# Router attention in pieces inside the second feed-forward stage, and the normalised end of attention on three engines

### What is the reference?

```python
x = x + _L1_gnn_ref(_layernorm(x), edge_index, ...)     # its end: (out - mu) / sqrt(var + EPS) * gamma + beta
...
h = (x_flat @ W_gat).reshape(M, HEADS, NUM_EXPERTS)
e = leaky_relu(a_src[src] + a_dst[dst], negative_slope=0.2)
e_max = segment_max(e, dst)
ee = exp(e - e_max[dst])
denom = segment_sum(ee, dst)
agg = segment_sum(h[src] * (ee / (denom[dst] + 1e-16))[:, :, None], dst)
scores = _layernorm(agg, ln_gamma, ln_beta).reshape(M, HEADS, NUM_EXPERTS).mean(1)
topk_s, topk_i = top_k(scores, TOP_K)
w = softmax(topk_s)
for ei in range(NUM_EXPERTS):
    g = where(topk_i == ei, w, 0.0).sum(-1)
    hh = gelu(x @ W1[ei] + b1[ei])
    out = out + g[..., None] * (hh @ W2[ei] + b2[ei])
```

### What does the change do?

The router's edge sums become pieces. The class `EdgeSums` cuts the 1,024 columns into 22 pieces of 41 and a rest of 122. Step 3 and each later step of the feed-forward stage takes one piece: VectorE does its maxima after the second expert, ScalarE its exponentials after the third, VectorE its sums after the fourth, and the sums are stored. Each piece carries on from the last one's edge values, so the long passes and two of the three carries over partitions are gone; the maxima are now taken after the slope. The rest of 122 columns, one join over the partitions and the 98 fetches follow in `finish`. The normalised end of attention gets a function of its own: GpSimd adds the bias and beta, ScalarE applies mean and deviation, VectorE does the rest, and four pairs are under way at once. Constants that nothing uses are dropped.

```diff
+class EdgeSums:
+    G, LAG = 41, 3
+    def __init__(self, nc, K, c, cols, H, F, table, sorted_keys, start, count, adn, fill, rsum, arena):
...
+        self.NG = NCH - self.LAG
+        self.REST = cols - self.NG * self.G
+        assert self.REST >= self.G and self.NG % 2 == 0
...
+    def span(self, g):
+        return (g * self.G, self.G if g < self.NG else self.REST)
+    def fetch(self, pool):
+        nc, G = self.nc, self.G
+        nc.gpsimd.indirect_dma_start(self.began[:, :], None, self.table,
+                                     bass.IndirectOffsetOnAxis(ap=self.head0[:, 0:1], axis=0)).then_inc(self.began_in, 16)
+        for b in range(NB):
+            nc.gpsimd.indirect_dma_start(self.fill, bass.IndirectOffsetOnAxis(ap=self.starti[:, b:b + 1], axis=0),
+                                         self.adn[:, b, :], None, bounds_check=P * self.cols - 1, oob_is_err=False)\
+                .then_inc(self.placed, 16)
+        for g in range(self.NG + 1):
+            col, n = self.span(g)
+            if g >= 2:
+                pool.wait_ge(self.rows_in[g % 2], 16 * G * (g // 2))
+            for u in range(col, col + n):
+                nc.gpsimd.indirect_dma_start(self.rows[:, u, :], None, self.table,
+                                             bass.IndirectOffsetOnAxis(ap=self.src[:, u:u + 1], axis=0))\
+                    .then_inc(self.rows_in[g % 2], 16)
+    def load(self, sp, g, col, n):
+        if isinstance(g, int) and g == 0:
+            sp.wait_ge(self.placed, 16 * NB)
+        else:
+            sp.wait_ge(self.diff_ready, g)
+        sp.dma_start(self.ad[:, 0:n, :], self.fill.rearrange("(p c) w -> p c w", p=P)[:, bass.ds(col, n), :])\
+          .then_inc(self.ad_in, 16)
+    def store(self, sp, g, col, n):
+        sp.wait_ge(self.piece_done, g + 1)
+        sp.dma_start(self.rsum.rearrange("(p c) w -> p c w", p=P)[:, bass.ds(col, n), :],
+                     self.rows[:, bass.ds(col, n), :]).then_inc(self.kept, 16)
+    def weigh(self, act, g, n):
+        act.wait_ge(self.diff_ready, g + 1)
+        self.nc.scalar.activation(self.diff[:, :, 0:n, :], self.diff[:, :, 0:n, :], ACT.Exp).then_inc(self.exp_ready, 1)
+    HIGHS, SUMS = 11, 3
+    def highs(self, dve, g, col, n, landed):
+        nc, H, W, X = self.nc, self.H, self.W, self.X
+        tt, ts, scan = nc.vector.tensor_tensor, nc.vector.tensor_scalar, nc.vector.tensor_tensor_scan
+        link = Link(dve, self.piece, g * (self.HIGHS + self.SUMS))
+        ad, score, fade = self.ad[:, 0:n, :], self.diff[:, 0, 0:n, :], self.diff[:, 1, 0:n, :]
+        first, inner, low = self.first[:, bass.ds(col, n)], self.inner[:, 0:n], self.low[:, 0:n]
+        high = lambda a, b: self.rows[:, bass.ds(col + a, b - a), W:X]
+        edge, began = self.edge[:, W:X], self.began[:, W:X]
+        ts(low, first, LOW, None, ALU.mult)
+        link(ts(inner, first, -1.0, 1.0, ALU.mult, ALU.add))
+        dve.wait_ge(self.began_in, 16)
+        dve.wait_ge(self.ad_in, g * 16 + 16)
+        for h in range(H):
+            m = scan(ad[:, :, h], inner, ad[:, :, h], began[:, h:h + 1], ALU.mult, ALU.add)
+        link(m)
+        dve.wait_ge(*landed)
+        link(tt(score, self.rows[:, bass.ds(col, n), 0:H], ad, ALU.add))
+        link(nc.vector.scalar_tensor_tensor(out=score, in0=score, scalar=SLOPE, in1=score, op0=ALU.mult, op1=ALU.max))
+        for h in range(H):
+            m = scan(high(0, n)[:, :, h], low, score[:, :, h], edge[:, h:h + 1], ALU.add, ALU.max)
+        link(m)
+        link(tt(fade[:, 1:n, :], high(0, n - 1), high(1, n), ALU.subtract))
+        link(tt(fade[:, 0:1, :], edge.unsqueeze(1), high(0, 1), ALU.subtract))
+        link(tt(fade, fade, low.unsqueeze(2).to_broadcast([P, n, H]), ALU.add))
+        link(tt(score, score, high(0, n), ALU.subtract))
+        link(nc.vector.tensor_copy(edge.unsqueeze(1), high(n - 1, n)))
+        link(nc.vector.tensor_copy(began, ad[:, n - 1, :]))
+        dve.sem_inc(self.diff_ready, 1)
+        assert link.n == self.HIGHS
+    def sums(self, dve, g, col, n):
+        nc, H, W, D = self.nc, self.H, self.W, self.D
+        link = Link(dve, self.piece, g * (self.HIGHS + self.SUMS) + self.HIGHS)
+        weight, fade = self.diff[:, 0, 0:n, :], self.diff[:, 1, 0:n, :]
+        rows = lambda a, b, c, d: self.rows[:, bass.ds(col + a, b - a), c:d]
+        msg = rows(0, n, H, W).rearrange("p c (h d) -> p c h d", h=H)
+        dve.wait_ge(self.exp_ready, g + 1)
+        link(nc.vector.tensor_tensor(msg, msg, weight.unsqueeze(3).to_broadcast([P, n, H, D]), ALU.mult))
+        for f in range(W):
+            h = f if f < H else (f - H) // D
+            m = nc.vector.tensor_tensor_scan(rows(0, n, f, f + 1)[:, :, 0], fade[:, :, h],
+                                             weight[:, :, f] if f < H else rows(0, n, f, f + 1)[:, :, 0],
+                                             self.edge[:, f:f + 1], ALU.mult, ALU.add)
+        link(m)
+        link(nc.vector.tensor_copy(self.edge[:, 0:W].unsqueeze(1), rows(n - 1, n, 0, W)))
+        dve.sem_inc(self.piece_done, 1)
+        assert link.n == self.SUMS
+    def finish(self):
...
+                @block.gpsimd
+                def _(pool):
+                    pool.wait_ge(self.kept, 16 * (NG + 1))
+                    nc.gpsimd.indirect_dma_start(met[:, :], None, self.rsum,
+                                                 bass.IndirectOffsetOnAxis(ap=self.meeti[:, 0:1], axis=0))\
+                        .then_inc(met_in, 16)
+                    pool.wait_ge(merge_ready, 1)
+                    nc.gpsimd.indirect_dma_start(self.rsum, bass.IndirectOffsetOnAxis(ap=self.goali[:, 0:1], axis=0),
+                                                 merged[:, :], None, bounds_check=P * self.cols - 1, oob_is_err=False)\
+                        .then_inc(merge_out, 16)
+                    pool.wait_ge(merge_out, 16)
+                    for b in range(NB):
+                        nc.gpsimd.indirect_dma_start(sums[:, b, :], None, self.rsum,
+                                                     bass.IndirectOffsetOnAxis(ap=self.endi[:, b:b + 1], axis=0))\
+                            .then_inc(sums_in, 16)
+                @block.vector
+                def _(dve):
...
+                    self.highs(dve, NG, col, n, (self.rows_in[NG % 2], 16 * (self.G * (NG // 2) + self.REST)))
...
+                    self.sums(dve, NG, col, n)
+                    dve.sem_inc(spread, 1)
...
+                    dve.wait_ge(sums_in, 16 * NB)
+                    link(tt(sums, sums, self.has[:, :].unsqueeze(2).to_broadcast([P, NB, X]), ALU.mult))
+                    link(tt(sums[:, :, W:X], sums[:, :, W:X], tmpn[:, :].unsqueeze(2).to_broadcast([P, NB, H]), ALU.add))
+        return sums
...
+def finish_normed_attention(nc, K, name, acc, H, xin, xout, bias, gamma, beta, arena, beside):
...
+                def shift(n):
+                    pool.wait_ge(divided, n + 1)
+                    nc.gpsimd.tensor_tensor(t[n % R][:, :, :], t[n % R][:, :, :], param(0), ALU.add).then_inc(shifted, 1)
+                def lift(n):
+                    pool.wait_ge(x_in[n % R], 16 * (n // R + 1))
+                    nc.gpsimd.tensor_tensor(x[n % R][:, :, :], x[n % R][:, :, :], param(2), ALU.add).then_inc(raised, 1)
+                pool.wait_ge(par_in, 48)
+                for n in range(N):
+                    shift(n)
+                    lift(n)
+            @block.scalar
+            def _(act):
+                def root(n):
+                    act.wait_ge(var_ready, n + 1)
+                    nc.scalar.activation(sd[n % R][:, :, :], mv[n % R][:, :, 1:2], ACT.Sqrt,
+                                         bias=K["eps"][:, 0:1]).then_inc(sd_ready, 1)
+                def norm(n):
+                    act.wait_ge(off_ready, n + 1)
+                    if n >= R:
+                        act.wait_ge(done, n - R + 1)
+                    for j in range(2):
+                        m = nc.scalar.activation(u[n % R][:, j, :], t[n % R][:, j, :], ACT.Identity,
+                                                 bias=off[n % R][:, j, :], scale=rstd[n % R][:, j, :])
+                    m.then_inc(normed, 1)
...
+                def divide(n):
+                    if n >= R:
+                        dve.wait_ge(normed, n - R + 1)
+                    tt(heads(t[n % R][:, :, :]), heads(acc[:, 2 * n:2 * n + 2, 0:DIM]),
+                       rden[:, 2 * n:2 * n + 2, :].unsqueeze(3).to_broadcast([P, 2, H, D]), ALU.mult)\
+                        .then_inc(divided, 1)
+                def spread(n):
+                    dve.wait_ge(shifted, n + 1)
+                    for j in range(2):
+                        m = nc.vector.bn_stats(stats[n % R][:, j, :], t[n % R][:, j, :])
+                    m.then_inc(counted, 1)
+                    dve.wait_ge(counted, n + 1)
+                    for j in range(2):
+                        m = nc.vector.bn_aggr(mv[n % R][:, j, :], stats[n % R][:, j, :])
```

(161 more changed lines are left out.)

409 lines of the change are left out of this document (179 added, 230 removed).

### Where does the old version spend its time?

The page is one execution under the profiler, slowest core; times in us unless marked ns, Lnnn a source line. Parts: engine busy times, 40 slices in busy tenths (PEclk is TensorE's granted clock), DMA queues, the critical chain, the costliest instruction groups (busy, mean ns, idle before and its releaser), DMA issues. The chain is left out here.

```text
span 10760.5 us, 119086 instructions
## 1 busy us (share of the span) xinstructions
PE 7240.6 (67%) x22829; PEld 4370.2 (41%) x22829; DVE 6016.5 (56%) x16972; ACT 3260.9 (30%) x7177; POOL 5173.4 (48%) x5337
## 2 busy tenths in 40 slices
PE   0155666666654999999996766666664289999500
PEld 0143333333332555555554333333332266666300
DVE  7966666666665433334226777777777821111448
ACT  0023333333331333333323443434442122222100
POOL 0037777777750000000335777777773067777430
PEclk9577777778777999999997777777776589999755
DMA  1044444444444000000225444444444322222117
GB/s 61 4 148 110 109 111 109 110 109 110 110 79 128 12 12 12 12 12 15 18 18 156 112 112 111 112 112 112 112 112 92 109 66 53 55 55 55 38 51 287
DMA packets 601858, 893.44 MB, mean 83 GB/s; under 512 B 204602, under 2 KB 456470, under 8 KB 600426
## 3 DMA queue, kind: packets, MB, share of 16 engines
q0 software_dynamic: 237312, 568.36, 21.7%
q1 hardware_dynamic: 324184, 282.92, 8.4%
q10 hardware_dynamic: 39954, 38.50, 1.0%
HBM read 735.55 MB, written 166.55 MB: 84 GB/s over the span
## 5 line engine op out<-in xcount | busy, mean ns | idle before, releaser
L1047 POOL DMA_INDIRECT k_arena<-htab,g1sm_src x1856 | 1854.0, 999 | 587.1 <-issue 514.5
L1047 POOL DMA_INDIRECT k_arena<-htab,g0sm_src x1856 | 1832.1, 987 | 575.2 <-issue 528.2
L1151 PE MATMUL g1sm_sump<-k_arena,g1sm_to 128*128 128x264 f32 x3712 | 1586.2, 558 | 656.9 <-DVE g_acc L1310 627.7
L1151 PE MATMUL g0sm_sump<-k_arena,g0sm_to 128*128 128x260 f32 x3712 | 1456.4, 526 | 572.0 <-DVE g_acc L1310 472.3
L1296 DVE TENSOR_TENSOR k_arena<-k_arena 128x256 f32<-128x256 f32 x3712 | 1512.5, 408 | 430.8 <-issue 278.6
L1151 PEld LDWEIGHTS g1sm_sump<-k_arena,g1sm_to 128*128 128x128 f32 x3712 | 815.2, 258 | 1373.1 <-DVE k_arena L1296 732.6
L1151 PEld LDWEIGHTS g0sm_sump<-k_arena,g0sm_to 128*128 128x128 f32 x3712 | 780.9, 248 | 1206.4 <-issue 640.3
L2163 POOL DMA_INDIRECT re_rows<-rtab,re_src x1024 | 968.5, 946 | 338.2 <-issue 338.2
L1770 POOL DMA_DIRECT2D x<-f_y x25 | 19.2, 768 | 1998.3 <-DVEq L1961 1907.8
L1952 DVE SCALAR_TENSOR_TENSOR f_ysum<-f_yp,f_wgt,f_ysum 128x256 f32<-128x256 f32 x700 | 306.1, 479 | 1130.9 <-PE f_yp L1877 1127.9
L1310 DVE TENSOR_TENSOR g_acc<-g_acc,g0sm_sump 128x260 f32 x1856 | 771.7, 416 | 227.7 <-issue 150.3
(11 more groups left out here) (459 smaller groups left out, 8807.3 us busy)
## 6 DMA issues: line engine op xcount, KB each, us to landing
z<-k_arena SPq DMA_DIRECT2D x100, 512.0 KB, 2.9
gs_zs<-z SPq DMA_DIRECT2D x49, 1024.0 KB
k_arena<-htab,g0sm_src POOLq DMA_INDIRECT x1856
k_arena<-htab,g1sm_src POOLq DMA_INDIRECT x1856
f_x<-x SPq DMA_DIRECT2D x50, 512.0 KB, 3.8
re_rows<-rtab,re_src POOLq DMA_INDIRECT x1024
htab<-g1nt_rows POOLq DMA_DIRECT2D x50, 272.0 KB, 2.8
htab<-g0nt_rows POOLq DMA_DIRECT2D x50, 264.0 KB, 2.8
```

The source lines that it names most:

```text
L1047: nc.gpsimd.indirect_dma_start(slot[a][:, u, :], None, table, bass.IndirectOffsetOnAxis(ap=src[a][:, u:u + 1], axis=0)).then_inc(landed[a] ...
L1151: nc.tensor.matmul(sump[u % BANKS][:, 0:W], to[u // LOT % RING][:, u % LOT, :], slot[a][:, u, 0:W], start=True, stop=True).then_inc(summed, 1)
```

### What were the times without the change?

| | us |
|---|---|
| median of 3 runs | 10,756.06 (10,752.89 to 10,759.96) |
| profiled execution, time | 10,762.09 |
| profiled execution, span | 10,760.5 |
| TensorE busy (matmul) | 7,240.6 |
| VectorE busy | 6,016.5 |
| GpSimd busy | 5,173.4 |
| ScalarE busy | 3,260.9 |

### What happened to the run time?

The kernel now needs 2.4% less time.

The changed kernel takes 10,493.4 us (median of 8 runs, 10,481.5 to 10,502.5) against 10,755.0 us for the kernel before (8 runs). The ratio is 0.9756, with a 95% interval of 0.9745 to 0.9767: 262 us less. The profiled execution took 10,505.3 us, its span 10,503.2 us.

The account below looks back on a forecast made before the run. The router's tail was taken to lie wholly on the path, and the feed-forward stage to stay bound by GpSimd's gathers, which end last. Sum: 10,756 − 212 + 12 − 21 = 10,535 us, likely 10,475 to 10,585.

Parts of the forecast that it names:

- the gain of 220 us: Whole kernel: 212 us less in the tail, 12 us given back, 21 us less in the normalised end.
- 383 us falling to 171 us: Tail behind the second feed-forward stage: 122 columns about 26 us, storing 8, joining about 15, 98 fetches 122; 212 us less.
- The way to a slower kernel that was named: Feed-forward steps: VectorE's waits stall TensorE some 12 us in each of 22 steps, pairs lengthen to 6 us; chance 0.02.
- The 10,850 us named for that case: Whole kernel: forecast time if TensorE stalls in the feed-forward steps and the normalised end's pairs lengthen; chance of slower 0.02.
- The 12 us set aside for slower gathers and a longer preparation: Second feed-forward stage: gathers beside a busier VectorE and the longer preparation give back some 12 us.
- 4.5 us per pair: Normalised end of attention: 49 pairs at 4.5 us in place of 4.93, 21 us less in all.
- the full 75 us: Normalised end of attention: gain if GpSimd's two adds are fully hidden, about 3.4 us a pair staying on VectorE; chance 0.3.
- the give-back that did not come: Second feed-forward stage: some 12 us lost again to gathers beside a busier VectorE and the longer preparation.

### Why was the prediction right, and where its terms were off?

The forecast was 10,535 us, likely 10,475 to 10,585; 10,493 us were measured. The direction and both stages were right, and the time fell into the range; the gain of 220 us was 42 us short.

**The main cause of the gain: the router's edge sums no longer stand behind the second feed-forward stage.** From GpSimd's last gather to the point where all sums are fetched it took 387.5 us before and takes 161.1 us now, 226 us less; with 8 us of longer preparation and 3 us less up to the last gather, 221 of the 262 us lie here. With the router's pieces alone, and the normalised end left as it was, the kernel took 10,518 us, 237 us less. The forecast had 383 us falling to 171 us between VectorE's first pass of the tail and the end of the fetches; 157 us were measured. The mechanism held and the size was 14 us off: the passes over 122 columns took 20 us in place of 26 (a share of the old passes, where the new ones are shorter), the store 5 in place of 8, the join up to the first fetch 8 in place of 15, and the fetches 124 in place of 122.

**Three fifths hiding, two fifths less work.** The forecast treated the tail as moved. With the new sequence of passes put unhidden behind the stage, the kernel took 10,628.5 us and the tail 295.6 us. So 92 us of the 226 come from passes that no longer exist (220 us of passes became 128): carrying the edge value along the columns replaces two of three carries over the partitions, and the correction of every sum (20 operations over 1,024 columns, 53.8 us in the profile before) becomes that of one row in each partition. 134 us come from work done while TensorE is busy. Done there in pieces, the work is dearer: 223 us of VectorE for 902 columns, where the wide passes keep it busy for 114 us with 1,024.

**TensorE was not stalled.** The way to a slower kernel that was named, VectorE's waits inside the steps holding TensorE up, did not come: TensorE is busy 350 of 350 us, the experts' matmuls take 1,399.7 us from the first to the last against 1,400.7 before, and from the first placement (GpSimd's first transfer of the stage) to the last gather it takes 1,429 us against 1,432 us. (The 10,850 us named for that case are some 20 us low: 12 us in each of 22 steps and 6 us a pair add up to 10,872 us.) The 12 us set aside for slower gathers and a longer preparation were 8 us of preparation and nothing from the gathers, and that was luck. A gather beside the scans can take 1.77 us in place of 0.94, and the mean of all 1,024 grew from 946 to 966 ns, 21 us in all, more than was set aside; but the idle time in front of them fell from 338 to 315 us. Before, nine pauses of some 3.2 us each stand among the gathers, 29 us in all, in the changed kernel one of 3.4 us. With the new passes unhidden there are nine again, so the pauses go with the pieces inside the steps; why is not shown.

**The normalised end: right mechanism, a size 8 us off.** 4.5 us per pair were forecast, 4.3 us measured, 29 us gained in the stage (254.9 to 226.0 us) instead of 21; alone it made the kernel 26 us faster (10,729.7 us). The reason given for not taking the full 75 us, GpSimd's two adds of bias and beta holding VectorE up, was right, too: these adds and VectorE's operations with two tile inputs hold each other up. In the trace a multiplication that takes 0.68 us alone takes 1.79 us when GpSimd's add of 1.26 us started 0.02 us before it, and ends 0.55 us after the add. With the two adds left out VectorE's three wide operations of a pair (the division, the multiplication by gamma and the last addition) fell from means of 0.84, 1.06 and 1.11 us to 0.68 and 0.69, and the stage to 176.2 us, 79 us below the kernel before. VectorE's idle time in the stage did not fall (20 us with the adds, 23 without), so the 50 us between the two are longer operations and not waits from engine to engine. So moving two adds of 0.69 and 0.66 us off VectorE costs VectorE 1.0 us of longer operations per pair, three quarters of what it saved. The Trainium skill, "SBUF — State Buffer", "Who interferes with whom", says that a VectorE instruction with two SBUF inputs contends with a GpSimd instruction that reads SBUF; the trace agrees, with 1.79 us in place of 0.68. The statistics, which have one tile input, take 0.41 us with the adds and without.

**What was not in the sum: the stages before.** The change also drops three unused constants, and the two message-sum stages, whose code it does not touch, are 12 us shorter in the profile. With the constants alone dropped the kernel took 10,746.0 against 10,754.1 us, 8 us less, but the interval of the ratio (0.9983 to 1.0001) takes in no difference; with the router's pieces alone 19 us are left over (237 us gained, of which its own stages account for 218). In the first of the two stages the gathers' mean is 981 or 982 ns in all five profiles without the constants and 986 or 987 ns in both with them, so these 10 us go with the constants. Why is open; that the later tiles lie at other addresses was not separated from anything else.

So of the 42 us that the forecast missed, about 14 are the tail, 7 the give-back that did not come, and 8 the normalised end. The remaining 13 us are placed in part only: between the two profiles the message sums are 12 us shorter and the stages between them 5 us longer (they scatter by 9 us over seven profiles), and the profiles differ by 257 us where the medians differ by 262.

### What carries over to other kernels?

A serial epilogue behind a TensorE-bound stage is worth cutting into pieces when the engine that runs it idles there, but look first at what a new sequence makes unnecessary: here two fifths of the tail's gain (92 of 226 us) was work that vanished and needed no hiding. Small pieces are dear (twice VectorE's time for fewer columns) and pay only where the engine idles anyway. Check the bound of the host stage (here a gather that ends after TensorE), and lag the pieces behind the data, so that no engine waits in order for a late row; three steps were enough here, and no other lag or size of piece was run. When work moves to GpSimd to relieve VectorE, price it as VectorE time to a large part as long as VectorE's operations beside it have two tile inputs: here three quarters of it came back as longer operations.

### What did the runs show of the hardware that was not expected?

A GpSimd add of 128 x 512 in float32 takes 1.26 us at best where VectorE takes 0.66 to 0.69 us, 1.8 to 1.9 times as long; the Trainium skill, "GPSIMD Engine Reference", "Elementwise — side-by-side cycle accounting", gives 1.96 times at 2,048 elements, and the trace comes near it at 512. The blocking goes both ways, and the engine that starts second pays: an add that started 0.16 us after VectorE's division of 0.68 us took 1.65 us, and GpSimd's adds have a mean of 1.49 us on x and 1.29 us on t.

A scan (a running sum along the columns) takes 2.69 us for 1,024 columns, 0.44 us for 122 and 0.31 us for 41, so cutting it into pieces of 41 nearly triples its cost per column.

In the kernels without 1,024 bytes of unused tiles in each partition the mean of 1,856 indirect gathers is 5 ns lower, 10 us in a stage of 2,600 us. So a stage that two kernels share, line for line, can differ by 0.4% between them; whether the tiles' addresses do it is not shown.
